# Sampled attention interpolated ahead of its products, and product keys' weighted rows summed on TensorE

### What is the reference?

```python
# second attention: 16 heads of 8, 5 sampled places per query and head
ix = ((xg + 1.0) * key_len - 1.0) / 2.0
x0 = jnp.floor(ix)
dx = ix - x0
w0 = (1.0 - dx)[..., None]
w1 = dx[..., None]
sk = 0.5 * (w0 * _gather_pad0(Kh, i0) + w1 * _gather_pad0(Kh, i1))
sv = 0.5 * (w0 * _gather_pad0(Vh, i0) + w1 * _gather_pad0(Vh, i1))
scores = jnp.einsum('bhqd,bhqkd->bhqk', Qh / math.sqrt(HD), sk)
attn = jax.nn.softmax(scores, axis=-1)
ctx = jnp.einsum('bhqk,bhqkd->bhqd', attn, sv)

# last feed-forward: 8 heads, two sets of 32 keys, one of 1024 pairs taken by each head
sim = jnp.einsum('pbnhd,hkpd->pbnhk', q, keys)
vals, idx = jax.lax.top_k(sim, PK_TOPK)
...
scores, pk_indices = jax.lax.top_k(all_scores, FINAL_TOPK)
weights_down = w_down[indices]
weights_up = w_up[indices]
h = jnp.einsum('bnd,bnhkd->bnhk', x, weights_down)
h = jax.nn.gelu(h, approximate=False) * jax.nn.relu(scores)
return jnp.einsum('bnhk,bnhkd->bnd', h, weights_up)
```

### What was edited?

In the sampled attention GpSimd turns the high half of the table into the difference between high and low neighbour. VectorE then forms low + fraction x difference, on 640 elements a time, ahead of the product with the query, and the same for the values ahead of the product with the weights. In the last feed-forward the choice of a tile is cut into `seen` and `choose`, the second a group later; a fifth buffer takes rows; the weights go to 8 diagonal matrices (ScalarE), TensorE sums the 8 weighted halves in PSUM two groups later, and VectorE adds the sum in one operation.

```diff
@@ product_keys
             def gather(pool, t):
                 pool.wait_ge(k["idx"], t + 1)
-                if t >= 4:
-                    pool.wait_ge(k["added"], t - 3)
+                if t >= 5:
+                    pool.wait_ge(free7_dve, added(t - 5))
...
-            def choose(dve, ch, t):
+            def seen(dve, ch, t):
                 dve.wait_ge(free7_act, emptied(place["ps", t])[0])
...
                 nc.vector.tensor_tensor(best, s3, wide(km), ALU.is_ge).then_inc(k["seen"], 1)
+
+            def choose(dve, ch, t):
+                km, ki = kmax[:, t % 2, :], kidx[:, t % 2, :]
                 dve.wait_ge(k["seen"], t + 1)
...
-            def add(dve, ch, t):
+            def weigh(dve, t):
                 dve.wait_ge(k["act"], acted(t))
-                ch.link(nc.vector.tensor_tensor(hv[:, t % 4, :], act_h[:, t % 4, :], esc[:, t % 8, :], ALU.mult))
+                nc.vector.tensor_tensor(hv[:, t % 4, :], act_h[:, t % 4, :], esc[:, t % 8, :], ALU.mult).then_inc(k["hv"], 1)
+
+            def add(dve, arrived, t):
+                src = arrived("up", t)
+                nc.vector.tensor_tensor(xa[:, t, :], xa[:, t, :], src[:, 0:D], ALU.add).then_inc(free7_dve, 1)
+
+            def diagonals(act, t):
+                act.wait_ge(k["hv"], t + 1)
+                if t >= 2:
+                    act.wait_ge(turn7, place["up", t - 2] + 1)
                 for h in range(PKH):
-                    ins = nc.vector.scalar_tensor_tensor(xa[:, t, :], rows_g[t % 4][:, h, D:2 * D], hv[:, t % 4, h:h + 1], xa[:, t, :],
-                                                         ALU.mult, ALU.add)
...
+                    ins = nc.scalar.activation(diag[t % 2][h // 4][:, h % 4, :], ident[:, :], ACT.Identity, scale=hv[:, t % 4, h:h + 1])
+                ins.then_inc(k["diag"], 1)
+
+            def up(pe, take, t):
+                k_ = take("up", t)
+                pe.wait_ge(rows_in[t % 4], 16 * PKH * (t // 4 + 1))
+                pe.wait_ge(k["diag"], t + 1)
+                for h in range(PKH):
+                    mm = nc.tensor.matmul(ps[:, k_, 0:D], diag[t % 2][h // 4][:, h % 4, :], rows_g[t % 5][:, h, D:2 * D],
+                                          start=h == 0, stop=h == PKH - 1)
+                mm.then_inc(turn7, 1)
@@ cross_attention, tensor
                     if G + 1 <= last:
                         maximum_rows(G + 1)
+                    if keys_after and G >= 11:
+                        K_.up(pe, take, G - 11)
@@ cross_attention, vector
+                    if keys_after and G >= 7:
+                        K_.choose(dve, ch, G - 7)
                     if keys_after and G >= 8:
                         K_.dot(dve, ch, G - 8)
...
                     if keys_after and G >= 6:
-                        K_.choose(dve, ch, G - 6)
+                        K_.seen(dve, ch, G - 6)
+                    if keys_after and G >= 11:
+                        K_.add(dve, arrived, G - 11)
                     if keys_after and G >= 9:
-                        K_.add(dve, ch, G - 9)
+                        K_.weigh(dve, G - 9)
...
                     for t in range(LOOPED + 1, NTT):
+                        K_.seen(dve, ch, t)
                         K_.choose(dve, ch, t)
+                        K_.weigh(dve, t - 3)
+                        if t >= LOOPED + 2:
+                            K_.add(dve, arrived, t - 6)
                         K_.dot(dve, ch, t - 2)
-                        K_.add(dve, ch, t - 3)
                     for t in range(NTT - 2, NTT):
                         K_.dot(dve, ch, t)
-                        K_.add(dve, ch, t - 1)
-                    K_.add(dve, ch, NTT - 1)
+                        K_.weigh(dve, t - 1)
+                        K_.add(dve, arrived, t - 4)
+                    K_.weigh(dve, NTT - 1)
+                    for t in range(NTT - 4, NTT):
+                        K_.add(dve, arrived, t)
@@ sampled_attention, gpsimd
-                        nc.gpsimd.tensor_tensor(raw_table, raw_table, bias_table, ALU.add).then_inc(s1["rest"], 1)
+                        ch.link(nc.gpsimd.tensor_tensor(raw_table, raw_table, bias_table, ALU.add))
+                        one = keys_of(raw_table)
+                        ch.link(nc.gpsimd.tensor_tensor(one[:, :, 1, :], one[:, :, 1, :], one[:, :, 0, :], ALU.subtract))
+                        one = values_of(raw_table)
+                        nc.gpsimd.tensor_tensor(one[:, :, 1, :], one[:, :, 1, :], one[:, :, 0, :], ALU.subtract).then_inc(s1["rest"], 1)
@@ sampled_attention, vector, scores
-                    ch.link(nc.vector.tensor_tensor(kq, kq, q_rows[b % 3][:, g, :, :].rearrange("p t (h e) -> p (t h) e", h=HG)
-                                                    .unsqueeze(2).to_broadcast([P, NT * HG, 2 * NK, HD]), ALU.mult))
-                    ch.link(nc.vector.tensor_reduce(s2.rearrange("p t r s -> p (t r s)"), gk[n % 2].rearrange("p (r e) -> p r e", e=HD),
-                                                    AX_X, ALU.add))
+                    here = gk[n % 2].rearrange("p (r s e) -> p r s e", s=2, e=HD)
+                    low_key, step_key = here[:, :, 0, :], here[:, :, 1, :]
+                    ch.link(nc.vector.tensor_tensor(step_key, step_key, fraction(b, g).unsqueeze(2).to_broadcast([P, NT * POINTS, HD]), ALU.mult))
+                    ch.link(nc.vector.tensor_tensor(low_key, low_key, step_key, ALU.add))
+                    by_head = low_key.rearrange("p (t r) e -> p t r e", r=NK)
+                    ch.link(nc.vector.tensor_tensor(by_head, by_head, q_rows[b % 3][:, g, :, :].rearrange("p t (h e) -> p (t h) e", h=HG)
+                                                    .unsqueeze(2).to_broadcast([P, NT * HG, NK, HD]), ALU.mult))
                     e_ = se[n % 2]
-                    ch.link(nc.vector.tensor_tensor(s2, s2, share[:, b % 2, :, gs_, :], ALU.mult))
-                    ch.link(nc.vector.tensor_reduce(e_, s2, AX_X, ALU.add))
+                    ch.link(nc.vector.tensor_reduce(e_.rearrange("p t r -> p (t r)"), low_key, AX_X, ALU.add))
...
+                def between(n):
+                    low_value, step_value = values(n)
+                    ch.link(nc.vector.tensor_tensor(step_value, step_value, per_value(fraction(n // 4, n % 4)), ALU.mult))
+                    ch.link(nc.vector.tensor_tensor(low_value, low_value, step_value, ALU.add))
...
                     if 2 * n + 4 < 2 * N_UNITS:
                         chosen(2 * n + 4)
+                    between(n)
                     weights(n)
```

More of the change, by code:

```diff
@@ L49 @@
 Blocks = namedtuple("Blocks", "sync last_rows gpsimd results settled vector combine tensor scalar")
-Keys = namedtuple("Keys", "rstd gather stats normed choose dot add store turn similar turned similar_out gelu")
+Keys = namedtuple("Keys", "rstd gather stats normed seen choose dot add store turn similar turned similar_out gelu weigh diagonals up")
 Parts = namedtuple("Parts", "sync gpsimd vector tensor scalar ahead_gpsimd ahead_vector ahead_tensor ahead_scalar")
@@ L621, in build @@
                                           "hot", "signs", "pv", "out", "shift", "steps", "o")}
-        k = {n: sem("k_" + n) for n in ("stats", "mean", "rstd", "xn", "seen", "idx", "dot", "act", "hv", "added")}
+        k = {n: sem("k_" + n) for n in ("stats", "mean", "rstd", "xn", "diag", "seen", "idx", "dot", "act", "hv", "added")}
         i0 = {n: lsem("i0_" + n) for n in ("qm", "s", "a", "c", "m", "p", "t", "pt", "o", "turn", "y")}
@@ L2036, in product_keys @@
         def product_keys(place, emptied, finished):
+            old_rows = arena[:, 14400 + 4 * 2 * D:14400 + 4 * 2 * D + PKH * 2 * D]
             at[0] = 14400 + 4 * 2 * D + B * NT * RW + T
+            diag = [wq_rows[:, :, :, :].rearrange("p a b c -> p (a b c)")[:, 0:PKH * P].rearrange("p (h c) -> p h c", h=PKH)]
+            diag = [[diag[0][:, 0:4, :], diag[0][:, 4:8, :]], [ws1[:, :].rearrange("p (h c) -> p h c", h=4), ws2[:, :, :]]]
             sims = carve(2, 2 * PKH * PKN); best = carve(16, PKN); ranked = carve(16, PKN); prod = carve(PKH, D)
@@ L2044, in product_keys @@
             rows_g = [wide_rows[j // 2][:, j % 2 * PKH * 2 * D:(j % 2 + 1) * PKH * 2 * D].rearrange("p (h d) -> p h d", h=PKH) for j in range(4)]
+            rows_g.append(old_rows.rearrange("p (h d) -> p h d", h=PKH))
             PAIRED = 8
@@ L2057, in gather @@
                 pool.wait_ge(k["idx"], t + 1)
-                if t >= 4:
-                    pool.wait_ge(k["added"], t - 3)
+                if t >= 5:
+                    pool.wait_ge(free7_dve, added(t - 5))
                 for h in range(PKH):
-                    pool.indirect_dma_start(out=rows_g[t % 4][:, h, :], out_offset=None, in_=A["w_ud"],
+                    pool.indirect_dma_start(out=rows_g[t % 5][:, h, :], out_offset=None, in_=A["w_ud"],
                                             in_offset=bass.IndirectOffsetOnAxis(ap=eidi[:, t % 8, h:h + 1], axis=0))\
@@ L2112, in store @@
```

(59 more changed lines are left out.)

23 lines of the change are left out of this document (10 added, 13 removed).

### What does the profiler show before the change?

The page is one execution under the profiler, slowest core; times in us unless marked ns, Lnnn a source line. Parts: engine busy times, 40 slices in busy tenths (PEclk is TensorE's granted clock), DMA queues, the critical chain, the costliest instruction groups (busy, mean ns, idle before and its releaser), DMA issues. The chain is left out here.

```text
span 1627.6 us, 26091 instructions
## 1 busy us (share of the span) xinstructions
PE 1129.7 (69%) x9332; PEld 733.3 (45%) x9332; DVE 1013.8 (62%) x2979; ACT 608.7 (37%) x1145; POOL 587.4 (36%) x685
## 2 busy tenths in 40 slices
PE   1467878798777993676564599778768977866620
PEld 0333434343335981566564388333338943322200
DVE  2455776866743435699999466445542435678897
ACT  0123534443333541676473233044424512433300
POOL 7033323314152553011122544111354531266675
PEclk8578989997888995555555699888959987877555
DMA  4920000000004212554450122140012210032232
GB/s 113 338 63 1 1 1 1 1 1 14 1 27 138 73 60 80 136 140 105 119 133 19 43 62 62 53 127 1 15 38 63 73 56 13 6 90 80 82 104 80
DMA packets 74247, 106.22 MB, mean 65 GB/s; under 512 B 11501, under 2 KB 55712, under 8 KB 71616
## 3 DMA queue, kind: packets, MB, share of 16 engines
q1 hardware_dynamic: 59968, 72.16, 15.9%
q0 software_dynamic: 14144, 32.32, 6.5%
HBM read 77.10 MB, written 27.33 MB: 64 GB/s over the span
## 5 line engine op out<-in xcount | busy, mean ns | idle before, releaser
L859 POOL DMA_INDIRECT y_d<-arena,goal x138 | 133.2, 965 | 174.6 <-DVE arena L942 101.6
L1722 DVE CUSTOM_DVE_ANT_0 arena<-ps,far 128x512 f32<-128x512 f32 (+3 forms) x256 | 116.4, 488 | 62.9 <-PE ps L1407 61.4
L2061 POOL DMA_INDIRECT wide<-in_w_ud,arena x128 | 130.1, 1016 | 69.6 <-issue 36.5
L3002 PE MATMUL ps<-wide,arena 78*128 78x32 bf16 x3840 | 110.8, 187 | 43.4 <-DVE arena L3227 28.8
L3002 PEld LDWEIGHTS ps<-wide,arena 78*128 78x128 bf16 x3840 | 109.6, 104 | 53.9 <-DVE arena L3227 30.6
L1018 PEld LDWEIGHTS ps<-arena 128*128 128x128 f32 (+1 forms) x1012 | 123.2, 191 | 4.1
L1018 PE MATMUL ps<-arena 128*128 128x128 f32 (+1 forms) x1012 | 123.6, 274 | 0.0
L1324 POOL TENSOR_SCALAR_AFFINE_SELECT arena<-arena 128x520 f32<-128x520 f32 (+1 forms) x64 | 41.4, 659 | 156.1 <-ACT arena L1595 156.0
L1595 ACT ACTIVATE arena<-ps 128x1024 f32<-128x1024 f32 x80 | 78.4, 1022 | 51.3 <-PE ps L1428 51.3
L1407 PE MATMUL ps<-fr 32*128 32x256 f32 (+3 forms) x256 | 83.0, 403 | 15.7 <-DVE arena L1722 14.0
L1009 PE MATMUL ps<-arena 128*128 128x256 f32 x368 | 90.6, 390 | 1.6 <-DVE arena L918 1.6
(11 more groups left out here) (526 smaller groups left out, 2601.8 us busy)
## 6 DMA issues: line engine op xcount, KB each, us to landing
arena<-low_d SPq DMA_DIRECT2D x32, 780.0 KB
xs_d<-zrow SPq DMA_DIRECT2D x1, 10320.0 KB, 36.8
arena<-xs_d SPq DMA_DIRECT2D x69, 129.0 KB, 2.1
arena<-y_d SPq DMA_DIRECT2D x16, 256.0 KB, 3.3
arena<-in_w SPq DMA_DIRECT2D x2, 1408.0 KB, 8.7
y_d<-arena,goal POOLq DMA_INDIRECT x138, 2.3
wide<-in_Wfc SPq DMA_DIRECT2D x1, 2048.0 KB, 11.9
wide<-in_Wproj SPq DMA_DIRECT2D x8, 256.0 KB, 6.8
```

Of the source, the lines that this page charges most:

```text
L859: pool.indirect_dma_start(out=y_d, in_=yb[:, i % 2, c, :], in_offset=None, out_offset=bass.IndirectOffsetOnAxis(ap=goal[:, i % 4, c:c + 1] ...
L1722: ins = nc.vector.tensor_tensor_reduce(junk[:, n % 2, 384 * i:384 * i + w], ps[:, n % 2, 384 * i:384 * i + w], far[:, T - w:T], 1.0, 3 * N ...
L2061: pool.indirect_dma_start(out=rows_g[t % 4][:, h, :], out_offset=None, in_=A["w_ud"], in_offset=bass.IndirectOffsetOnAxis(ap=eidi[:, t % 8 ...
L3002: mm = nc.tensor.matmul(ps[:, 2 * (i % 3) + h // 2, col:col + 4 * HD], ring[m_ % 4][:, h * NK + p_, t % 2 * P:t % 2 * P + P], table[n // 4 ...
```

### What were the times without the change?

| stretch, us | what runs | PE | DVE | ACT | POOL | PE clock |
|---|---|---|---|---|---|---|
| 740 to 760 | sampled attention | 10.50 | 19.21 | 8.68 | 5.92 | 0.50 |
| 820 to 840 | sampled attention | 15.30 | 19.24 | 14.06 | 6.50 | 0.50 |
| 1380 to 1400 | last attention alone | 17.10 | 9.57 | 11.12 | 0.00 | 1.00 |
| 1460 to 1480 | last attention with product keys | 14.35 | 15.85 | 7.61 | 10.96 | 0.67 |
| 1500 to 1520 | the same | 10.27 | 16.37 | 7.07 | 13.11 | 0.68 |
| 1580 to 1600 | product keys alone | 0.00 | 18.71 | 0.94 | 15.43 | 0.50 |

### What happened to the run time?

New time over old: 0.9917, so faster.

The change made the kernel 0.8% faster: 1616.62 us (median of 5 runs, 1613.27 to 1617.41) against 1631.4 us for the kernel before (5 runs, 1626.34 to 1634.0), a ratio of 0.9917 with a 95% interval of 0.9889 to 0.9945. In another set of executions the ratio was 0.9926 (0.9902 to 0.9949). The profiled execution of the changed kernel took 1613.27 us, with a span of 1611.0 us against 1627.6 us, 16.6 us less. One run of the changed kernel in the later set took 1747.17 us at a mean granted clock of 0.677 in place of about 0.8, and is left out of its figures.

What follows compares the result with a forecast made beforehand. VectorE was taken to bound the sampled attention, and gathers the product keys behind the loop. About 12 us gained in the first and 4 us lost in the second gave 1629 - 12 + 4 = 1621 us, range 1606 to 1635.

Steps and rivals of the forecast that it cites:

- The sampled attention is bound by VectorE, and its operations on half the elements save about 0.45 us a unit: Sampled attention: VectorE, busy 19.2 of 20 us, is the bound; 640-element operations at about 825 ns save 7 us over 16 units.
- The wait for the exponentials, 5.3 us, vanishes behind the interpolation of the values: Sampled attention: the wait for the exponentials, 5.3 us in all, is covered by the interpolation put ahead of it.
- The loop of the product keys gets shorter, so that the gathers begin about 7 us earlier: Product keys inside the loop: fewer VectorE additions save 2.5 us a group, later nearer 1; gathers begin about 7 us earlier.
- The rival: Loop: TensorE's matmuls and waits lengthen groups from 11 on by 2 us each; 1638 us; only slower overall given, 0.14.
- Behind the loop the gathers set the pace, whatever VectorE saves: Product keys behind the loop: gathers pace at 9.5 us a tile, whatever VectorE saves.
- The gather of tile 15 waits 6 us for a buffer that is freed behind the dot product of tile 14, and tiles 11 to 14 lose 3 us more: Behind the loop: fifth buffer freed late, GpSimd waits 6 us before tile 15; tiles 11 to 14 lose some 3 us together.
- Diagonals and matmuls behind the last rows cost 3.5 us more than the additions: After the last dot product: 8 diagonals and 8 matmuls, about 6 us, replace additions of 2.8, some 3.5 us more.
- The product keys come out 4 us slower: Product keys as a whole: the gain in the loop and the losses behind it come out about 4 us slower.
- The stages between the two have no term in the sum: Stages between sampled attention and product keys: the prediction's sum, 1629 - 12 + 4, gave them no gain or loss.

### Why was the prediction right on the time, and which of its terms missed?

The forecast was 1621 us, faster by 8 us, with a range of 1606 to 1635 us; measured were 1616.62 us, 14.8 us faster by the medians. The main cause is the sampled attention: its 16 units (4 batches by 4 groups of heads) went from 222.9 to 214.1 us, because VectorE, busy 19 of 20 us there, works on half the elements and waits less for the exponentials. With that part of the change alone, on the kernel before, the time was already 0.9926 of before (0.9895 to 0.9957), against 0.9917 for the whole change. With the product keys' part alone it was 0.9997. In what follows, the product keys are the last feed-forward in 16 tiles of 128 rows, each with 8 gathers by GpSimd, and the loop is the attention that holds the first ten tiles.

- *The sampled attention is bound by VectorE, and its operations on half the elements save about 0.45 us a unit.* The first is right, the size was somewhat less. 640 elements had been put at 825 ns from rows of 512 and 1024 elements, and took 814 to 830 ns in six of eight lines. The other two have medians of 824 and 826 ns, but means of 886 and 887 ns, for single operations beside GpSimd's took up to 1.81 us. By the replaced operations the unit saves 7.04 - 6.70 = 0.34 us, 5.5 us in all, where 7 were forecast. That VectorE paces the units was shown by lengthening them: two added operations of 236 ns a unit made the changed kernel's units 8.3 us longer and its time 8.3 us longer by the medians, 5.7 us by the ratios to the kernel before. The Trainium skill, VectorE: DVE Perf Modes, section on the TRN2 errata, gives (N+151)/0.96 ns for an fp32 `tensor_tensor` of N elements; an estimate by that formula for 640 is 824 ns, and by that rule the trace agrees (825 ns for the addition).
- *The wait for the exponentials, 5.3 us, vanishes behind the interpolation of the values.* Mis-sized. It fell to 2.1 us, so 3.2 us were gained and not 5.3. With the 5.5 us of the operations that is the 8.8 us of the units, where 12 were forecast. Hold-ups beside GpSimd changed place and gave nothing: an unchanged subtraction took 2.4 us less (426 to 277 ns), an unchanged operation of a norm 2.1 us more (340 to 606 ns).
- *The loop of the product keys gets shorter, so that the gathers begin about 7 us earlier.* Right. Counted from the first gather, those of tile 8 begin 8.3 us earlier. The rival, that TensorE's added matmuls lengthen the loop by as much and the kernel ends at 1638 us, is excluded by that.
- *Behind the loop the gathers set the pace, whatever VectorE saves.* Right. In the kernel before no gather behind 1528.63 us waits for VectorE, and in the changed one VectorE's freed time became idle time, with 41.9 us of waits for gathered rows in place of 10.2. The pace itself had been misread from the chain, whose list leaves short pieces out: a tile takes 10.9 us before, by the starts of tiles 8 and 15 at 1528.63 and 1604.91 us, and not 9.5.
- *The gather of tile 15 waits 6 us for a buffer that is freed behind the dot product of tile 14, and tiles 11 to 14 lose 3 us more.* The first was right: 5.62 us in the trace, and with the addition of tile 10 put ahead of that dot product the stretch from the first gather to the end fell from 206.9 to 201.1 us, and the time to 1611.95 us. The second was mis-sized: one wait of 1.44 us ahead of tile 11, and none at tiles 12 to 14.
- *Diagonals and matmuls behind the last rows cost 3.5 us more than the additions.* Nearly: 13.7 against 10.9 us from the last landing to the end, 2.8 us.
- *The product keys come out 4 us slower.* Mis-sized, and mis-added: the terms 7 us gained against 6, 3 and 3.5 us lost come to 5.5 us slower, not 4. Measured were 8.3 us gained in the loop, less 5.9 us up to tile 15 and 2.8 us at the end, which is about nothing, and nothing it was: 206.9 us before and after.
- *The stages between the two have no term in the sum.* Missed. In the two traces the stages between the sampled attention and the last norm, whose code is the same, took 512.6 us before and 505.4 us after, at a higher granted clock. The two other terms missed by 3.2 us too much gain in the sampled attention and 4 us too much loss in the product keys, which cancel: forecast were -12 + 4 = -8 us, and the two parts gave -8.8 + 0. That these two cancel is luck. What the time was better than the forecast, some 4 to 7 us, lies outside both parts.

On that last term the runs say this. The stretch took 511.2 and 512.6 us in two traces of the kernel before, 505.4 and 508.4 us in two of the changed one, 514.7 us with the product keys' part alone, and 505.2 and 507.5 us in kernels with the old units that were lengthened by 6.5 us or shortened by 5.8 us. With the new units lengthened to the old 222.4 us it took 504.3 us. So a short stretch needs neither the new code nor units that end earlier. It goes with the granted clock: the same 2236 matmuls kept TensorE busy for 401.4 us at a mean clock of 0.88 and for 412.5 us at 0.85, while VectorE's work stayed at 257.2 us. What sets the clock stays open; nothing was run that moves the clock alone. The Trainium skill, TensorE: Matmul & The Clock Gate, Part 1 (the HAM clock gate), says that the window by which the clock is gated doesn't start anew with the kernel, so that one kernel is clocked differently from run to run; these traces agree as far as they go, but one or two traces of a kernel don't tell a shifted phase from an effect of the edit.

The medians point the other way. Take from each median time what the traces gave for the units and the product keys. For the whole change 1195.6 and 1194.7 us remain in two sets, against 1201.6 and 1199.4 us for the kernel before in the same sets; with tile 10 added earlier 1195.9 and with the units lengthened 1197.1 us remain, against 1201.2 us. That is 4 to 6 us less in all four. It is 1.9 us less with the sampled attention's part alone, 1.5 us more with the product keys' part alone, 0.3 and 2.7 us less with the old units shortened and lengthened, and 2.8 us less for the kernel before run again without an edit. So the remainder is hardly chance alone in the changed kernel, though no run shows by what the change would bring it about.

How much the change can claim is open to that extent. Two comparisons put the gain at 0.83 and 0.74% of 1631 and 1629 us, 13.5 and 12.1 us, of which the units are 8.8 us; the intervals reach down to 9.0 and 8.3 us, so that the units alone lie at the edge of both. The 8.8 us are shown; the 4 to 6 us beside them are not explained.

### What carries over to other kernels?

Cutting an engine's work pays where that engine sets the pace: 5.5 us of shorter operations and 3.2 us less waiting in stages at 19 of 20 us busy were worth more than 40 us of additions taken off the same engine in a stage that waited for gathers. When a ring gets a buffer more but the consumer moves two steps back, write down for the last tiles which instruction frees each buffer and what stands ahead of it in its engine's order; here one line moved was worth 5.8 us of that stretch in the trace and 4.7 us by the medians. And when a whole program is compared, cut the traces at fixed instants, and trace both kernels twice before a difference in untouched stages is given to the change.

### What did the runs show of the hardware that was not expected?

An untouched stretch of some 510 us with 2236 matmuls varied by 10 us over ten traces, 504.3 to 514.7 us, with TensorE's busy time (401.4 to 412.5 us) and the granted clock (0.88 to 0.85), while the stretches bound by VectorE or by gathers repeated within half a microsecond: 222.9 and 223.4, 214.1 and 214.3, 206.9 and 206.6 us.

Some of VectorE's operations are held up while GpSimd runs one of its own. In the kernel before, VectorE:

```profile
749.68 0.97 DVE L3242 TENSOR_TENSOR arena<-arena 128x160 f32<-128x160 f32 x1
750.68 0.32 DVE L3243 TENSOR_REDUCE arena<-arena 128x80 f32<-128x160 f32 x1
...
751.31 2.36 DVE L3246 TENSOR_TENSOR arena<-arena 128x80 f32<-128x80 f32 x1
...
763.35 0.32 DVE L3242 TENSOR_TENSOR arena<-arena 128x160 f32<-128x160 f32 x1
...
764.33 0.24 DVE L3246 TENSOR_TENSOR arena<-arena 128x80 f32<-128x80 f32 x1
```

and GpSimd at the same time:

```profile
749.30 1.16 POOL L2887 TENSOR_TENSOR ws<-ws,wide 78x512 f32<-78x512 f32 x1
751.20 1.15 POOL L2887 TENSOR_TENSOR ws<-ws,wide 78x512 f32<-78x512 f32 x1 [0.73 <-ACT wide L3111]
752.31 1.26 POOL L2876 TENSOR_TENSOR x_all<-x_all,bo 128x512 f32<-128x512 f32 x1
```

The same two instructions take 0.32 and 0.24 us when GpSimd is idle, and 0.97 and 2.36 us beside it; the second ends at 753.67 us, 0.10 us after GpSimd. In the changed kernel, where VectorE reaches its next operations sooner, the same work of GpSimd falls on four operations of a norm that take 1.10 us together in the kernel before (VectorE's line, then GpSimd's):

```profile
746.74 3.24 DVE L668 TENSOR_SCALAR keep<-x_all,mv,rstd 128x128 f32<-128x128 f32 x4
...
747.26 1.16 POOL L2945 TENSOR_TENSOR ws<-ws,wide 78x512 f32<-78x512 f32 x1 [0.73 <-ACT wide L3169]
748.37 1.26 POOL L2930 TENSOR_TENSOR x_all<-x_all,bo 128x512 f32<-128x512 f32 x1
```

So it is not only operations on two tensors that are held up: L668 reads one tensor and two scalars a row. A reduction was not: L3301 took its usual 0.82 us from 745.38 us on, beside a GpSimd operation from 745.36 to 746.53 us. This is why the means of short operations in the sampled attention (458 and 426 ns, with medians of 325 and 241 ns) are no durations of theirs. By means against medians the hold-ups came to about 5.1 us before (L3242 and L3246) and 4.7 us after (L3298, L3320, L3304 and L668): a part of what a change there seems to save only falls on another instruction. No run here took GpSimd's work away, so this rests on the times in the traces.
